# One layer of latent attention with rotary keys and a top-2 expert block on eight cores: order of weight casts and loads, eight input buffers, and softmax sums inverted on VectorE

### What is the reference?

```python
xn = layernorm(x)                                   # x: (4, 4096, 1024) f32, no scale or bias
# attention: 16 heads, 64 + 32 (rotary) wide, latents of 512
c_Q, c_KV, k_R = xn @ W_DQ.T, xn @ W_DKV.T, rope(xn @ W_KR.T)
q = concat(heads(c_Q @ W_UQ.T), rope(heads(c_Q @ W_QR.T)))
k = concat(heads(c_KV @ W_UK.T), k_R for every head);  v = heads(c_KV @ W_UV.T)
s = where(causal, clip(q @ k.T, -80, 80), -inf)
attn = softmax(s / sqrt(96)) @ v
a = attn @ W_O.T
# experts: 1 shared, 8 routed, top 2, width 2048
gates = sigmoid(xn @ Wg); vals, idx = top_k(gates, 2); vals /= vals.sum()
shared = (silu(xn @ Ws1) * (xn @ Ws3)) @ Ws2
routed = sum over the two experts of vals * (silu(xn @ We1[e]) * (xn @ We3[e])) @ We2[e]
out = x + a + (shared + routed) / 3
```

### What was edited?

- The row of sums leaves PSUM with its unit (65 rows), is read into a 128x4 tile by a transfer, inverted by VectorE's reciprocal, and goes out and back as before; ScalarE's Ln and Exp of the row are gone. The multiply comes 19 steps after a unit's last product, not 13; there are four staging tiles, not three.
- The casts of the expert weights are half pieces up to the end of attention, and the last 31 are whole pieces, paced through the shared blocks.
- The output weights are loaded one pair at a time during attention; the shared pieces are loaded one after another from the end of the last build on.
- The rows of the first two routed blocks are fetched before the last casts are waited for.
- The 32 scatters of the routing table are spread between the casts of the first pair; x has eight buffers, not four.

```diff
 
     U_LAST = [max(n for n in range(NS) if unit_of(n) == u) for u in range(64)]
     LAG = 3
-    AT_LN = {U_LAST[u] + LAG + 1: u for u in range(64)}
-    AT_RE = {U_LAST[u] + LAG + 2: u for u in range(64)}
-    AT_MU = {U_LAST[u] + LAG + 13: u for u in range(64)}
+    AT_EV = {U_LAST[u] + LAG + 1: u for u in range(64)}
+    AT_RC = {U_LAST[u] + LAG + 8: u for u in range(64)}
+    AT_MU = {U_LAST[u] + LAG + 19: u for u in range(64)}
     SLOTS = max(AT_MU) + 1
     X_AT = 7 * PER + 40
 
...
         for dst, src in ((ident_bf, d_idb), (ident_f32, d_idf), (wg, d_wg)):
             e.dma_start(out=dst[:], in_=src).then_inc(s_c, 16)
         for i in range(NT):
-            if i >= 4:
-                e.wait_ge(a_xnb, i - 3)
-                if i - 4 < OWN:
-                    e.wait_ge(v_xnf, i - 3)
-            e.dma_start(out=x_t[i % 4][:], in_=d_x[128 * i:128 * i + 128, :]).then_inc(s_x[i % 4], 16)
+            if i >= 8:
+                e.wait_ge(a_xnb, i - 7)
+                if i - 8 < OWN:
+                    e.wait_ge(v_xnf, i - 7)
+            e.dma_start(out=x_t[i % 8][:], in_=d_x[128 * i:128 * i + 128, :]).then_inc(s_x[i % 8], 16)
             if i % 4 == 3:
                 g = i // 4
                 if g >= 2:
...
             for row in (64, 96):
                 e.dma_start(out=kb[1][a][row:row + 32, :], in_=krope[:]).then_inc(s_kr1, 16)
 
-        for u in range(64):
-            e.wait_ge(a_re, u + 1)
-            e.dma_start(out=d_rec[u:u + 1, :], in_=rr[32 * (u % 4):32 * (u % 4) + 1, :]
+        for n in sorted({**AT_EV, **AT_RC}):
+            if n in AT_EV:
+                u = AT_EV[n]
+                e.wait_ge(v_ev, u + 1)
+                if u >= 2:
+                    e.wait_ge(v_rc, u - 1)
+                e.dma_start(out=rs[u % 2][:],
+                            in_=stg[u % 4][64:65, :].rearrange("o (p c) -> o p c", c=4)
+                            ).then_inc(s_d1[u % 2], 16)
+            if n not in AT_RC:
+                continue
+            u = AT_RC[n]
+            e.wait_ge(v_rc, u + 1)
+            e.dma_start(out=d_rec[u, :].rearrange("(p c) -> p c", c=4), in_=rr[u % 2][:]
                         ).then_inc(s_d2, 16)
             e.wait_ge(s_d2, 16 * (u + 1))
             if u >= 2:
                 e.wait_ge(v_at, u - 1)
             e.dma_start(out=rb[u % 2][:], in_=d_rec[u:u + 1, :].to_broadcast([64, 512])
                         ).then_inc(s_d3[u % 2], 16)
-            if u == 8:
+            if u == 12:
 
                 e.wait_ge(s_sl, 512)
                 e.dma_start(out=tkf[:].rearrange("p (j c) -> p j c", c=2),
...
                 e.dma_start(out=wp[hp][:], in_=d_wp[hp]).then_inc(s_wp[hp], 16)
             cast(done)
             done += 1
-        for n in range(0, 64, 8):
+        for n in range(0, 63, 7):
             e.wait_ge(p_vv, n + 1)
             cast(done)
             done += 1
-
-        e.wait_ge(v_rt, 1)
         e.wait_ge(s_ini, 16)
-        for n in range(32):
+
+        def scatter(n):
+
             e.indirect_dma_start(
                 out=d_slot, out_offset=bass.IndirectOffsetOnAxis(ap=slot_i[:, n:n + 1], axis=0),
                 in_=sl_src[:, 2 * n:2 * n + 2], in_offset=None, bounds_check=last_slot,
                 oob_is_err=False).then_inc(s_sl, 16)
+
 
         for hp in range(7):
             if hp < 6:
...
                 e.dma_start(out=wp[hp % 2][:], in_=d_wp[hp + 2]).then_inc(s_wp[hp % 2], 16)
             else:
                 e.wait_ge(p_bld, 112)
+
+            e.wait_ge(p_pv, max(1, PER * hp))
+            if hp == 0:
+                e.wait_ge(s_kr0, 64)
+                e.wait_ge(s_kr1, 64)
+            e.dma_start(out=wo[hp][:], in_=d_wo[hp]).then_inc(s_wo, 16)
             for m in range(15):
                 e.wait_ge(p_s, PER * hp + 16 * m // 3 + 1)
                 cast(done)
                 done += 1
+                if hp == 0:
+                    if m == 0:
+                        e.wait_ge(v_rt, 1)
+                        scatter(30)
+                        scatter(31)
+                    scatter(2 * m)
+                    scatter(2 * m + 1)
 
         e.wait_ge(p_bld, 128)
-        for q in range(6):
+        for q in range(9):
+            if q == 2:
+                e.wait_ge(p_pv, 7 * PER)
+                e.dma_start(out=wo[7][:], in_=d_wo[7]).then_inc(s_wo, 16)
+            if q == 6:
+                e.wait_ge(p_s, 7 * PER)
+            if q:
+                e.wait_ge(s_w[q - 1], 16)
             e.dma_start(out=ring[q][:], in_=d_ws[q]).then_inc(s_w[q], 16)
-        e.wait_ge(p_pv, 7 * PER)
-        for q in range(6, 9):
-            e.dma_start(out=ring[q][:], in_=d_ws[q]).then_inc(s_w[q], 16)
-        for p in range(8):
-            e.dma_start(out=wo[p][:], in_=d_wo[p]).then_inc(s_wo, 16)
-        e.wait_ge(p_pv, NS)
+        e.wait_ge(p_s, NS)
         for q in range(9, 12):
             e.dma_start(out=ring[q][:], in_=d_ws[q]).then_inc(s_w[q], 16)
 
         for q in range(9, 12):
             e.wait_ge(s_w[q], 16)
-        while done < 192:
-            m = done - 129
-            e.wait_ge(p_h3, max(1, m))
-            cast(done)
-            done += 1
         for i in range(2):
-            e.wait_ge(s_cast[i], 16 * 96)
-
-        def rows_in(j):
-
-            b = OWN + j
-            e.wait_ge(p_x, b - 1)
-            e.indirect_dma_start(
-                out=xg[b % 2][:], out_offset=None, in_=d_xn,
-                in_offset=bass.IndirectOffsetOnAxis(ap=tok_i[:, j:j + 1], axis=0),
-                bounds_check=last_token, oob_is_err=False).then_inc(s_xq[b % 2], 16)
-
-        def add_rows(j):
-
-            e.wait_ge(a_y, j + 1)
-            if j:
-                e.wait_ge(s_add, 16 * j)
-            else:
-                for i in range(3):
-                    e.wait_ge(s_os[i], 16 * ((OWN - 1 - i) // 3 + 1))
-            e.indirect_dma_start(
-                out=d_out, out_offset=bass.IndirectOffsetOnAxis(ap=tok_i[:, j:j + 1], axis=0),
-                in_=yb[j % 4][:], in_offset=None, bounds_check=last_token,
-                oob_is_err=False, compute_op=ALU.add).then_inc(s_add, 16)
-
+            e.wait_ge(s_cast[i], 16 * 65)
+        for m in range(31):
+            x, q = divmod(65 + m, 12)
+            e.wait_ge(p_h3, 28 * m // 15 + 1)
+            if m:
+                e.wait_ge(s_cast[(m - 1) % 2], 16 * (65 + (m - 1) // 2 + 1))
+            e.dma_start(out=d_wb[q][128 * x:128 * x + 128, :], in_=d_we[q][128 * x:128 * x + 128, :]
+                        ).then_inc(s_cast[m % 2], 16)
 
         e.wait_ge(v_tk, 1)
         rows_in(0)
+        rows_in(1)
+        for i in range(2):
+            e.wait_ge(s_cast[i], 16 * (81 - i))
+
+
         for j in range(NBLK):
             b = OWN + j
-            if j + 1 < NBLK:
+            if 1 <= j < NBLK - 1:
                 rows_in(j + 1)
             for q, (mat, f) in enumerate(PIECES):
                 e.wait_ge((p_h1, p_y, p_h3)[mat - 1], 4 * (b - 1) + f + 1)
...
             e.wait_ge(v_pt, n + 1)
             if k == 0 and u >= 2:
                 e.wait_ge(v_ev, u - 1)
-                e.wait_ge(a_ln, u - 1)
             for j in range(2):
                 t = e.matmul(ps_at[u % 2][0:65, c0:512], v5[:, hp, 16 * j + k, a, :],
                              pt[n % 4][:, w * j:w * j + w], start=(k == 0 and j == 0),
...
                                            in1=mv, op0=ALU.max, op1=ALU.min).then_inc(v_pt, 1)
                 if n and build_at(n - 1) is not None:
                     build_out(*build_at(n - 1))
-            if n in AT_LN:
-                u = AT_LN[n]
+            if n in AT_EV:
+                u = AT_EV[n]
                 e.wait_ge(p_pv, U_LAST[u] + 1)
-                if u >= 3:
-                    e.wait_ge(v_at, u - 2)
-                e.tensor_copy(stg[u % 3][:], ps_at[u % 2][0:64, :]).then_inc(v_ev, 1)
+                if u >= 4:
+                    e.wait_ge(v_at, u - 3)
+                    e.wait_ge(s_d1[u % 2], 16 * (u // 2 - 1))
+                e.tensor_copy(stg[u % 4][:], ps_at[u % 2][0:65, :]).then_inc(v_ev, 1)
+            if n in AT_RC:
+                u = AT_RC[n]
+                e.wait_ge(s_d1[u % 2], 16 * (u // 2 + 1))
+                if u >= 2:
+                    e.wait_ge(s_d2, 16 * (u - 1))
+                e.reciprocal(rr[u % 2][:], rs[u % 2][:]).then_inc(v_rc, 1)
             if n in AT_MU:
                 u = AT_MU[n]
                 hp, r = divmod(u, 8)
...
             e.copy(out=kb[0][1][0:64, 512 * k:512 * k + 512], in_=ps_b[k % 2][64:128, :]
                    ).then_inc(a_bld, 1)
         e.wait_ge(v_rt, 1)
-        for n in range(SLOTS):
-            if n < NS:
-                w, _ = width(n)
-                e.wait_ge(p_s, n + 1)
-                if n >= 4:
-                    e.wait_ge(p_pv, n - 3)
-                e.activation(out=pt[n % 4][:, 0:2 * w].rearrange("p (j c) -> p j c", j=2),
```

(123 more changed lines are left out.)

### What did one profiled run look like?

The page is one execution under the profiler, slowest core; times in us unless marked ns, Lnnn a source line. Parts: engine busy times, 40 slices in busy tenths (PEclk is TensorE's granted clock), DMA queues, the critical chain, the costliest instruction groups (busy, mean ns, idle before and its releaser), DMA issues.

```text
span 2624.8 us, 36384 instructions; the slowest of 8 cores (2505.1 to 2624.8 us)
## 1 busy us (share of the span) xinstructions
PE 2184.2 (83%) x11058; PEld 1050.5 (40%) x11274; DVE 910.7 (35%) x1978; ACT 941.3 (36%) x1271; POOL 718.9 (27%) x806
## 2 busy tenths in 40 slices
PE   6879588888888888299999907888888888889897
PEld 5534233333333333144444403443434444444443
DVE  4554176667667765022222201111111111111111
ACT  4435278888888889000010000111111111111111
POOL 0000500000000002000000015555555555555553
PEclk7999799999999999699999959999999999999999
DMA  8973256566556556976666656447262535526100
GB/s 190 178 160 72 44 90 99 90 100 92 93 98 101 88 88 119 185 132 127 124 135 115 114 90 207 132 120 216 34 211 32 213 67 186 194 58 222 23 9 1
DMA packets 135847, 304.99 MB, mean 116 GB/s; under 512 B 70702, under 2 KB 71214, under 8 KB 121200
## 3 DMA queue, kind: packets, MB, share of 16 engines
q0 software_dynamic: 109408, 247.88, 47.2%
q1 hardware_dynamic: 23952, 50.57, 7.0%
q10 hardware_dynamic: 2304, 4.20, 0.4%
HBM read 784.39 MB, written 133.90 MB: 350 GB/s over the span
## 4 chain that ended last, share of the span: by engine, by line
PE 43%; DMA 21%; issue 12%; another core or an unknown queue 10%; ACT 8%; DVE 4%; ACTq 0%; DVEq 0%; POOL 0%; SPq 0%; POOLq 0%
DMA wb<-we 15%; PE ps_s L643 8%; PE ps_h L667 7%; PE ps_y L723 6%; PE ps_at L611 6%; PE ps_h L674 6%; ACT pt L1112 6%; DMA ring<-wb,widx 4%; DMA x_t<-x_perm 3%; PE ps_m L514 2%; PE ps_b L594 2%; PE ps_b L588 2%; PE ps_b L570 1%; PE ps_at L570 1%
## 5 line engine op out<-in xcount | busy, mean ns | idle before, releaser
L1133 ACT ACTIVATE sil<-ps_h 128x512 bf16<-128x512 f32 x220 | 131.6, 598 | 1272.6 <-PE ps_h L667 918.7
L482 POOL DMA_INDIRECT ring<-wb,widx x468 | 465.7, 995 | 443.7 <-PE ps_y L723 259.5
L1112 ACT ACTIVATE pt<-ps_s 128x1024 bf16<-128x1024 f32 (+3 forms) x640 | 543.8, 894 | 90.0 <-PE ps_s L643 77.4
L723 PE MATMUL ps_y<-ring,ht 128*128 128x512 bf16 x1709 | 428.5, 394 | 111.5 <-DVE ht L1007 89.3
L391 POOL DMA_DIRECT2D wb<-we x192 | 101.2, 527 | 1364.6 <-DMA wb<-we 894.3
L667 PE MATMUL ps_h<-ring,x_tr 128*128 128x512 bf16 x1723 | 428.1, 391 | 29.3 <-DMA ring<-wb,widx 15.1
L674 PE MATMUL ps_h<-ring,x_tr 128*128 128x512 bf16 x1719 | 414.6, 382 | 17.3 <-DMA ring<-ws 7.8
L643 PE MATMUL ps_s<-qb,kb 128*128 128x512 bf16 (+3 forms) x1242 | 330.7, 345 | 97.4 <-ACT pt L1112 81.8
L1001 DVE TENSOR_TENSOR hb<-ps_h,sil 128x512 bf16<-128x512 f32 x156 | 107.9, 692 | 719.3 <-PE ps_h L674 314.9
L611 PE MATMUL ps_at<-pt,v_all 128*65 128x512 bf16 (+3 forms) x1280 | 338.6, 347 | 3.2 <-DVE pt L956 3.0
L723 PEld LDWEIGHTS ps_y<-ring,ht 128*128 128x128 bf16 x1760 | 168.2, 100 | 295.7 <-issue 131.1
(11 more groups left out here) (124 smaller groups left out, 1565.7 us busy)
## 6 DMA issues: line engine op xcount, KB each, us to landing
wb<-we POOLq DMA_DIRECT2D x192, 512.0 KB, 6.2
x_t<-x_perm SPq DMA_DIRECT2D x32, 512.0 KB, 7.9
ring<-ws POOLq DMA_DIRECT2D x12, 1024.0 KB
rb<-recs SPq DMA_DIRECT2D x64, 128.0 KB, 4.4
xw<-x_perm SPq DMA_DIRECT2D x16, 512.0 KB, 6.6
out<-xw SPq DMA_DIRECT2D x16, 512.0 KB, 4.3
ring<-wb,widx POOLq DMA_INDIRECT x468
xn_rows<-xnb ACTq DMA_DIRECT2D x16, 256.0 KB, 11.3
```

The costliest lines, as they stand in the source:

```text
L482: e.indirect_dma_start(out=ring[q][:], out_offset=None, in_=d_wb[q], in_offset=bass.IndirectOffsetOnAxis(ap=widx[:, j:j + 1], axis=0), bou ...
L723: t = e.matmul(ps_y[hf][:, :], ht[b % 2][f][:, 128 * i:128 * i + 128], ring[q2][:, c0:c0 + 512], start=(b >= OWN and f == 0 and i == 0), s ...
L1112: e.activation(out=pt[n % 4][:, 0:2 * w].rearrange("p (j c) -> p j c", j=2), in_=ps_s[n % 2][:].rearrange("p (j c) -> p j c", j=2)[:, :, 0:w],
L1133: e.activation(out=sil[f % 2][:], in_=ps_h1[f % 2][:, :], func=AF.Silu).then_inc(a_sil, 1)
```

### What were the times without the change?

| what | value |
|---|---|
| median of 3 runs | 2678.87 us (2655.72 to 2706.8) |
| profiled execution, its own time | 2626.35 us |
| its span, slowest core (core 6) | 2624.8 us; the cores' spans 2505.1 to 2624.8 |
| busy: TensorE, VectorE, ScalarE, GpSimd | 2184.2, 910.7, 941.3, 718.9 us |
| casts of expert weights | 192 transfers of 512 KB, 6.2 us from issue to landing |
| HBM over the span | 784.39 MB read, 133.90 MB written, 350 GB/s |

### What was expected?

TensorE and ScalarE were taken to bound attention by turns, elsewhere mostly TensorE. Terms of 60 + 35 - 7 + 55 + 15 = 158 us off 2679 gave 2521 us, range 2460 to 2590.

### Faster or slower?

Change in run time: +5.1%.

The changed kernel takes 2794.63 us (median of 4 runs, 2790.64 to 2808.64) against 2667.3 us for the kernel before, measured beside it. The ratio is 1.051, with a 95% interval of 1.039 to 1.063. It is slower, where 2521 us was forecast. The profiled execution took 2790.64 us, with a span of 2788.9 us on its slowest core, core 0.

The account below looks back on a forecast made before the run.

Parts of the forecast that it names:

- Sums on VectorE: Attention: replacing two one-row activations per unit by a 128x4 VectorE reciprocal frees 81 us; 60 us taken as gained.
- The adverse case: Attention: three serial transfers at 10 us each stall VectorE and clipping; about 2740 us; slower by over 2% given 0.02.
- Seam after the attention: After attention: weights loaded by pair and pieces under the last pair save 35 us; one more trip costs 7 us.
- Seam before the routed blocks: Before routed blocks: whole casts ending with the last shared block save 50 us, early rows for two blocks 5 us.
- Prologue: Start of the kernel: eight x buffers save about 10 us, spread scatters perhaps 5 us.
- the other terms: Gains outside the sums: 35 us after attention, 55 us before the routed blocks, 15 us in the prologue.
- the 7 us for the third trip: Seam after attention: the last units' sums make one more trip, so 7 us come back as a loss.
- The 17 us for the first shared pieces: Seam after attention, kernel before: the first shared block waits about 17 us for the first pieces, cited to [rows 2].

### Why was the prediction wrong?

The main cause of the outcome: the inverted sums of each of the 64 units are written to DRAM from a 128x4 tile, as 128 pieces of 16 bytes. These writes slow the casts and the sums' own transfers, VectorE stands waiting for those, and TensorE waits for VectorE's clip. The new way of the sums alone, put into the kernel before, takes 1.063 times as long. With a 4x128 tile instead, 4 pieces of 512 bytes in the same place, the changed kernel takes 0.971 of the time before, not 1.051. With a write of 128 small pieces added to that, for which nothing waits, the half casts land in 7.1 to 8.5 us by core instead of 6, the DMA engines move 77 to 85 GB/s instead of 95 to 98 at the same busy share, the attention grows by 124 us, and the time rises to 2713.8 us (one execution) from 2546 to 2576. A gather with the same small pieces into SBUF added instead leaves 0.974.

Point by point:

- Sums on VectorE, forecast 60 us gained. This step failed. It priced the arithmetic, which is indeed small (the reciprocal takes 172 ns, and the scores' wait for exp fell from 61.8 to 13.8 us in 520 us), and left out of the sum that VectorE, in order, must wait for a transfer before it; the load of the small pieces stood nowhere in it. VectorE stood 252 us of the attention at the reciprocal and the multiply, 3.9 us a unit, and the attention grew by 228 us on the slowest core and 214 us in the median of the cores. With 4 pieces the attention still takes 750 us, against 736 us with the row work on ScalarE. The relief itself is there: the scores wait 16.6 us for exp instead of 54.1 in 480 us, an estimated 56 us over the 712 us of the attention. But TensorE then waits 35.2 us for the clip instead of 1.9, so three trips and a 4x128 reciprocal of 949 ns take it back.
- The adverse case, 2740 us: three transfers in series that take 10 us each, VectorE stalled and the clip held 3 us a unit, whole casts no faster than two halves. The path is the one that was seen, with VectorE waiting 3.9 us a unit, but a slower time had been given only 2 chances in 100. Its prices were off: the three transfers landed in 5.1 to 6.7 us (medians on cores 4 and 6), and the whole casts were faster than two halves. It also ascribed the slow transfers to the casts; the casts were slowed as well, by the small writes.
- Seam after the attention, forecast 28 us net gained; 50 us were lost on the slowest core, 38 in the median. The wait for the output weights went, as said. But the pieces did not come "under the last pair". The casts ahead of them in the same queue last as long as the attention: GpSimd issued the first piece 2 to 43 us behind the last score, by core, where before it was 11 to 19 us ahead on cores 4 to 7 and 10 to 18 us behind on cores 0 to 3. One at a time the pieces then come 8.5 to 11 us apart, and TensorE waited 87.3 us for them on the slowest core, against 45.9 us for pieces and output weights together before (66 to 98 us by core, against 38 to 72). The first shared block took 54 us instead of 27; every later one took 25.5 us as before. With the sums as before the stretch is still 48 us longer, and without the wait of each piece for the one before some 13 us of 476 come back; on a core where the first piece was issued 26 us ahead of the last score, it took 434 us.
- Seam before the routed blocks, forecast 55 us. The mechanism is right: the wait of 62.4 us (54.7 to 64.2 by core) is gone, the whole casts land in 11.0 us (11 to 12 were assumed) and end with the shared blocks, and the last stretch is 66 us shorter in the median of the cores. With the sums as before it is 88 us shorter on cores 4 to 7; why that is more than the wait stays open.
- Prologue, forecast 15 us with the scatters: 13 us in the median of the cores (320 to 306 us), 29 us on cores 4 to 7 and nothing on cores 0 to 3 (302 and 304 us).
- Without the new sums the rest of the change gives 2580.6 and 2585.6 us against 2634.7 us: about 50 of the 105 us that the other terms promised (35 + 55 + 15; the 7 us for the third trip do not arise there).
- Two inputs: the half casts before the routed blocks were taken as 6.9 us each, but the trace before gives 68.0 us in 12 waits, 5.7 us each, and 6.2 us from one issue to the next. The 17 us for the first shared pieces do not stand in the rows that were named for them; the trace has them (9.2 + 7.8). Neither changes the outcome.

The granted clock, 1.00 in mid-attention before and 0.88 after, goes with the stall and does not explain it: it fell where TensorE was held by the late clip (busy 179 of 250 us). In the kernel with 4x128 sums it is 0.97 to 1.00 there on cores 4 to 7, and the added small write alone lowers it to 0.90 to 0.96.

### What carries over to other kernels?

Count the pieces of a transfer, not only its bytes, when it writes to DRAM: 2 KB in 16-byte pieces every 14 us took an eighth to a fifth of the traffic of each core here. A layout with rows of 512 bytes avoided that, at the price of a reciprocal of 0.95 us a unit instead of 0.17 us. Before work is moved to an engine that runs in order between two others, add up what it must wait for there, not only what it computes. A load that is to be early must stand early in its queue: look at what is ahead of it in the queue and how long that lasts.

### What was not expected of the hardware?

- 128 writes of 16 bytes to DRAM, with no one waiting, slow the casts of 512 KB pieces from DRAM to DRAM from 6 us to 7.1 to 8.5 us by core, at an unchanged busy share of the DMA engines (0.59 to 0.61).
- The same 128 pieces from SBUF to SBUF have no such effect (casts 6.0 to 6.4 us, 95 to 99 GB/s).
- A 4x128 reciprocal on VectorE took 949 ns, a 128x4 one of the same 512 values 172 ns.
- Casts of whole pieces, twice the bytes, landed in 10.7 to 11.4 us on cores 0, 4 and 6 beside the shared blocks, against 6.0 to 6.2 us for halves there before, so the fixed part of such a transfer is small, an estimated 1.0 to 1.3 us by 2 x 6.0 - 11.0 and its like on the other two cores.
